# A decoder layer on eight cores: attention projections in three rounded passes, key weights split by quarters, the first context parts loaded a phase earlier, and the experts' biases by one-hot columns

## The chip, the cores and the metric

The kernel runs on the 8 cores of one Trainium2 chip, each with 2 of the 16 batch rows. The metric is the device time of the slowest core, in microseconds; lower is better. Nothing passes between the cores, so one core's trace tells the story: core 1, the slowest of the profiled execution.

## What is computed

One decoder layer in float32 (B = 2 per core, S = 56 tokens, so T2 = 112 rows; C = 256; 16 heads of 128; a context of 1500 rows for each batch row; 16 experts), cut to what matters:

```python
x = x + attn(layernorm(x))    # q, k, v = x @ W + b; rotary; masked scores; out = z @ W_O + b_O
x = x + xattn(layernorm(x), ctx)
#   core: quantised q, k, v of x (8 key groups), softmax, mix
#   xout: q of x against kx = LN(ctx @ w_k) of 1500 rows, softmax, times vx = ctx @ w_v
#   both quantised, then one projection wproj of [core, xout]
x = x + experts(layernorm(x)) # t @ gate, top 4 of 16; h = t @ w1[e] + b1[e];
#   act = a * sigmoid(1.702 a) * (b + 1); y = act @ w2[e] + b2[e]; sum over e of gate[e] * y
```

## The kernel before, in words

There are four phases on each core, and each engine runs its part of all four as one program: attention (`attention_phase`), cross (`cross_phase`: the core attention, and the queries for the context), context (`context_phase`) and experts (`expert_phase`). Semaphores alone tie the engines together. Inside a phase the order on each engine is a sorted list of steps; a step's place comes from tables of lags at the head of the phase (`A_...`, `X_...`, `C_...`), in units of one projection chunk or one context chunk. All DMAs of a phase are issued by SyncE in an order from the same tables. An engine takes its steps strictly in that order, so a wait holds everything behind it. TensorE and PE are one engine, VectorE is DVE, ScalarE is ACT, GpSimd is POOL, SyncE is SP.

**Rounded pairs.** A float32 matmul costs several passes. Where the kernel wants float32 accuracy for less, it keeps an operand as `hi` (rounded to the type fp32r by a ScalarE copy) and `lo` (VectorE or GpSimd: value minus `hi`) and adds three products: hi·hi, hi·lo, lo·hi. Before the change the keys, the context scores, the mixing and the experts' first layer work so; the attention projections do not: step `project` (L609 to L625) multiplies `xT` and `w` in float32 (L621, two `pe.matmul`, four MATMUL records in the trace), then adds the bias by a matmul of `sel` with `b_r` (L625). `sel` is a table of ones of 12 x 112 columns that ScalarE fills at L448.

**Attention phase.** There are 12 projection chunks (q, k, v of four heads, four times over). Beside them run the key units: the context's keys are only needed as a sum of squares per row. For each of 12 context parts (250 rows), `KeyUnits.split_hi` (ACT, L172) and `split_lo` (POOL, L186) split the part, and four units follow: `project` (PE, six matmuls, L218), `square` (ACT, L179), `sums` (DVE, L205); after each fourth unit `power` (POOL, L195 and L197) takes the root. 24 units are placed in the attention phase and 24 in the cross phase. They are TensorE's filler. The key weights come in two halves; per half DVE centres them (`key_centre`, L545 to L547), ACT rounds them (`key_hi`, L455), DVE subtracts (`key_lo`, L551).

**Cross phase.** x is normalised (POOL takes the root, L867), turned (L941), quantised, and 12 chunks are projected (L955). The last steps turn the row deviations (`rows_turn`, `rows_read`); SP stores them to DRAM and reads them back as `inv_dev`.

**Context phase.** 14 chunks of 128 query rows: score (L1385), soft (DVE, L1324), exp (ACT, L1226), scale (ACT, L1233), turn (L1393), `hi` (L1239) and `lo` (L1339), mix with the context (L1407). The context itself comes in parts of 3 x 125 rows: `load_C` (SP, L1182), `ctx_hi` (ACT, L1272) and `ctx_lo` (POOL, L1298). Its two buffers `stageC` lie in the buffers `sq` of the key units.

**Expert phase.** LN of x (POOL L1582), turn (L1645), `x_hi` (ACT, L1553), then per expert the hidden layer (six matmuls L1656, bias L1660), the gate (DVE), turn (L1666) and output (L1673). `w1` is loaded at L122, split by `w1_upper` (ACT, L127) and `w1_lower` (POOL and DVE, L134). The biases are loaded at L1533, after GpSimd has zeroed their buffer (L1577), rounded by ACT (L1550) and made a pair by POOL (L1586); ACT widens the selector `sel` (L1548).

Of the kernel before, what the change touches and what calls it, by code (L numbers as in the profile page):

```python
# [8 lines left out]
F32 = mybir.dt.float32  # L9
# [17 lines left out]
CH = 512  # L27
# [20 lines left out]
LO_ROW = 64  # L48
# [90 lines left out]
class KeyUnits:  # L139
# [120 lines left out]
def weights_there(pe, k, c):  # L260
    pe.wait_ge(k.w_loaded[c % NW], 16 * (c // NW + 1))
# [45 lines left out]
A_VALUES = 1.6  # L307
A_CHUNK_LAGS = {"copy": 0.6, "rotate": 1.09, "rotated": 1.92, "turn": 1.62, "turn_read": 2.06}
A_HEAD_LAGS = {"score": 2.76, "mask": 3.41, "sign": 3.65, "exp": 4.8, "sum": 5.86, "weigh": 5.74, "turn_w": 5.78, "turn_w_read": 6.56, "mix": 7.35, "mix_read": 8.95, "out": 9.99, "add": 11.26}
A_UNIT_LAGS = {"k_project": 0.02, "k_square": 0.81, "k_sums": 1.67}  # L310
A_UNIT_PARTS = ((14, 0.39, 12.14), (10, 12.45, 15.89))
A_POWER_LAG = 6.02

A_CONTEXT = {"key_centre": (-5.7, -0.43), "key_hi": (-0.86, 1.43), "key_lo": (-1.71, 2.86)}
A_SCALES = 6.4
A_PART_LAGS = {"ctx_hi": -3.0, "ctx_lo": -0.18}
A_TURN_KEYS = {"keys_turn": 5.45, "keys_turn_read": 5.65}

# [23 lines left out]
def attention_order():  # L342
# [1587 lines left out]
```

## Time and profile before

| | |
|---|---|
| three timed runs | 416.33, 428.83 and 429.26 us, median 428.83 |
| the profiled execution | 414.97 us |
| its span on core 1, first to last instruction | 413.2 us |
| spans of the eight cores | 404.1 to 413.2 us |
| share of the span busy: PE, DVE, ACT, POOL | 89%, 58%, 55%, 36% |
| chain that ended last: PE, DMA, DVE, ACT, POOL | 59%, 11%, 10%, 8%, 5% |

In the rows, times are microseconds from the span's start. "L218" is line 218 of the kernel before. `128x512` is partitions by elements. The bracket gives how long the engine had been idle before the row, and what ended that. "SPq" is SyncE's queue issuing a DMA. PEclk is the granted TensorE clock, 1.00 being 2.4 GHz and 0.50 the lower level of 1.2 GHz.

### The profile page before, as it was taken

Reading aid. Unit: us, or ns where it says so; the run is one execution under the profiler, and the core shown is the slowest. Engines: PE = TensorE matmul, PEld = TensorE weight load, DVE = VectorE, ACT = ScalarE, POOL = GpSimd, SP = SyncE. Lnnn points to the kernel's source line nnn. Section 1 sums busy time; section 2 is a strip of 40 time slices with the busy share of each in tenths; the row PEclk is TensorE's granted clock in tenths of the full one; section 3 lists DMA queues with packets and bytes.
Section 4 is the critical chain, followed back from the end, with each engine's and each line's share of the span. In section 5 each row is a group of like instructions: output and inputs, shape, how many; then the busy total and the mean of one; then the engine's idle time right before and its main releaser. Section 6 shows DMA issues by size and latency. Waiting matters only on the chain.

```text
span 413.2 us, 5748 instructions; the slowest of 8 cores (404.1 to 413.2 us)
## 1 busy us (share of the span) xinstructions
PE 367.8 (89%) x1943; PEld 293.7 (71%) x1943; DVE 240.4 (58%) x556; ACT 228.5 (55%) x452; POOL 147.2 (36%) x130
## 2 busy tenths in 40 slices
PE   3599999997999999878698999999999997188997
PEld 1257676875756666666577999997999897166775
DVE  2846757552674767842464366346336575469995
ACT  2434764731858765550876567456655755275652
POOL 1343648465446636700302012001310154355640
PEclk9799999998999999899899999999999999779999
DMA  6936243611652320005599423233650039999200
GB/s 139 346 90 209 46 186 95 234 51 26 144 161 104 103 102 0 2 1 130 124 192 229 142 76 112 76 75 76 190 187 1 29 102 301 300 333 348 75 2 11
DMA packets 21132, 53.20 MB, mean 129 GB/s; under 512 B 2816, under 2 KB 7888, under 8 KB 20976
## 3 DMA queue, kind: packets, MB, share of 16 engines
q1 hardware_dynamic: 21104, 52.84, 43.5%
q8 instruction: 16, 0.26, 0.3%
q14 instruction: 12, 0.10, 0.1%
HBM read 52.62 MB, written 0.21 MB: 128 GB/s over the span
## 4 chain that ended last, share of the span: by engine, by line
PE 59%; DMA 11%; DVE 10%; ACT 8%; POOL 5%; issue 4%; SPq 2%; DVEq 0%; ACTq 0%; POOLq 0%
PE banks L218 12%; PE banks L1407 10%; PE banks L1385 10%; DMA sq<-ctx_dram 6%; PE banks L1656 5%; PE banks L1393 3%; PE banks L955 3%; PE banks L621 3%; PE banks L1673 3%; POOL krs L197 2%; DMA stageT<-ctxT_dram 2%; DMA sq<-w_dram 2%; DMA d_b_raw<-b_dram 2%; PE banks L987 1%; ACT c_P L1226 1%
## 5 line engine op out<-in xcount | busy, mean ns | idle before, releaser
L1339 DVE TENSOR_TENSOR PT_lo<-banks,PT_hi 125x512 fp32r<-125x512 f32 x42 | 27.8, 684 | 37.1 <-ACT PT_hi L1239 37.0
L1239 ACT ACTIVATE PT_hi<-banks 125x512 fp32r<-125x512 f32 x42 | 24.1, 595 | 41.0 <-PE banks L1393 41.0
L1298 POOL TENSOR_TENSOR c_c_lo<-sq,c_c_hi 125x768 fp32r<-125x768 f32 x8 | 14.7, 1842 | 87.0 <-ACT c_c_hi L1272 87.0
L1407 PE MATMUL banks<-PT_hi,c_c_hi 125*128 125x256 f32 (+1 forms) x144 | 44.3, 307 | 0.2 <-issue 0.2
L205 DVE TENSOR_REDUCE kss<-sq 125x4 f32<-125x512 f32 x48 | 32.5, 681 | 18.7 <-ACT sq L179 18.5
L1407 PE MATMUL banks<-PT_lo,c_c_hi 125*128 125x256 f32 (+1 forms) x144 | 43.3, 300 | 0.0
L1407 PE MATMUL banks<-PT_hi,c_c_lo 125*128 125x256 f32 (+1 forms) x144 | 43.3, 300 | 0.0
L179 ACT ACTIVATE sq<-banks 125x512 f32<-125x512 f32 x48 | 28.7, 598 | 22.1 <-PE banks L218 22.1
L197 POOL TENSOR_TENSOR krs<-kss,mhalf 125x16 f32<-125x16 f32 x12 | 35.5, 2962 | 1.0
L1385 PE MATMUL banks<-cT_hi,q_hi 128*128 128x500 f32 x84 | 34.5, 411 | 0.6 <-ACT rows L233 0.6
L1393 PE MATMUL banks<-ident,c_P 128*125 128x128 f32 x168 | 25.4, 286 | 9.1 <-ACT c_P L1233 8.5
L1385 PE MATMUL banks<-cT_hi,q_lo 128*128 128x500 f32 x84 | 33.0, 393 | 0.0
L1385 PE MATMUL banks<-cT_lo,q_hi 128*128 128x500 f32 x84 | 32.9, 392 | 0.0
L1393 PEld LDWEIGHTS banks<-ident,c_P 128*125 128x125 f32 x168 | 22.8, 194 | 12.7 <-ACT c_P L1233 11.3
L1233 ACT ACTIVATE c_P<-c_P,c_rsum 128x500 f32<-128x500 f32 x42 | 28.4, 705 | 3.2 <-DVE c_rsum L1334 3.2
L1324 DVE CUSTOM_DVE_ANT_0 c_P<-banks,inv_dev 128x1500 f32<-128x1500 f32 x12 | 20.6, 1720 | 13.6 <-PE banks L1385 13.6
L1407 PEld LDWEIGHTS banks<-PT_hi,c_c_hi 125*128 125x128 f32 x144 | 27.2, 189 | 0.7 <-issue 0.4
L1407 PEld LDWEIGHTS banks<-PT_lo,c_c_hi 125*128 125x128 f32 x144 | 27.3, 190 | 0.5
L1407 PEld LDWEIGHTS banks<-PT_hi,c_c_lo 125*128 125x128 f32 x144 | 27.3, 189 | 0.0
L621 PE MATMUL banks<-w,a_xT 128*112 128x512 f32 x48 | 25.9, 667 | 1.0 <-DMA w<-w_dram 1.0
L218 PE MATMUL banks<-wk_hi,PT_hi 128*125 128x512 f32 x48 | 22.6, 471 | 2.0 <-POOL PT_lo L186 2.0
L218 PE MATMUL banks<-wk_hi,cT_hi 128*125 128x512 f32 x48 | 20.4, 424 | 4.4 <-DVE wk_lo L551 4.4
(297 smaller groups left out, 922.2 us busy)
## 6 DMA issues: line engine op xcount, KB each, us to landing
w<-w_dram SPq DMA_DIRECT2D x24, 512.0 KB, 6.4
d_w_raw<-w_dram SPq DMA_DIRECT2D x8, 512.0 KB, 9.1
d_w<-w_dram SPq DMA_DIRECT2D x16, 256.0 KB, 9.7
stageT<-ctxT_dram SPq DMA_DIRECT2D x15, 250.0 KB, 7.8
sq<-ctx_dram SPq DMA_DIRECT2D x8, 375.0 KB
stageT<-proj_w_dram SPq DMA_DIRECT2D x9, 256.0 KB, 5.1
spare<-attn_wo_dram SPq DMA_DIRECT2D x4, 512.0 KB, 6.6
sq<-w_dram SPq DMA_DIRECT2D x4, 512.0 KB, 10.5
```

Of the source, the lines that this page charges most:

```text
L179: act.activation(k.sq[u % 4], k.p_keys[u % 2][0:TT_C], ACT.Square, scale=float(D) ** -0.5).then_inc(k.k_squared, 1)
L197: pool.tensor_tensor(out, sums, half, ALU.pow).then_inc(k.k_powed, 1)
L205: dve.tensor_reduce(out, k.sq[u % 4], AX_X, ALU.add).then_inc(k.k_summed, 1)
L218: ins = pe.matmul(k.p_keys[u % 2][0:TT_C].rearrange("p g e -> p (g e)"), x[:, kc, t0:t0 + TT_C], w[:, kc, half * CH:(half + 1) * CH], star ...
L621: pe.matmul(k.pj[n % 2], xT[:, kc, :], k.w[n % NW][:, kc, :], start=kc == 0, stop=False)
L1233: act.mul(at, at, rsum[:, i % 4:i % 4 + 1]).then_inc(scaled, 1)
L1239: act.activation(k.PT_hi[0:TT_C, SLOT_OF[i], 4 * r:4 * r + 4, :], turned_at(i, r), ACT.Copy).then_inc(PT_hi_done, 1)
L1339: dve.tensor_tensor(k.PT_lo[0:TT_C, at[0], at[1], :], turned_at(i, r), k.PT_hi[0:TT_C, at[0], at[1], :].bitcast(F32), ALU.subtract).then_i ...
L1385: ins = pe.matmul(scores(i)[:, t, :], x[:, kc, b, m * QR:(m + 1) * QR], c[:, kc, :], start=n == 0, stop=n == len(terms) - 1)
L1393: ins = pe.transpose(turned_at(i, r)[:, a, :], P[i % 2][:, j * TT_C:(j + 1) * TT_C], k.ident[:])
L1407: ins = pe.matmul(mixed_at(n, kc), c[:, j, kc * 128:(kc + 1) * 128], p[0:TT_C, slots(n), j, :], start=j == 0 and t == 0, stop=j == NT_C - ...
L1656: pe.matmul(ph[e % NPH][:], x[:, kc, :], w[e % R1][:, kc, :], start=n == 0, stop=False)
```

## The change

1. **Attention projections.** x is turned into `x_hi` (ACT) and `x_lo` (DVE). Each weight chunk gets `w_hi` (ACT, into three places inside `q_lo`) and `w_lo` (DVE, written over the raw chunk). A projection is now six fp32r matmuls and the bias.
2. **Biases of the attention by one column.** `hot`, 48 x 16, is broadcast along the 112 rows in place of `sel`; ScalarE's fill of `sel` is gone; `b_raw` and `b_r` have 48 rows and not 112.
3. **Key weights by quarters.** Centre, hi and lo are done on 512 columns at a time, with semaphore counts per quarter, and the first unit of each half waits for each quarter just ahead of its matmul.
4. **Context parts 0 and 1** are issued in the cross phase, ahead of the second store of the rows, after a wait for the last sum of squares (`sq` is then free).
5. **Experts.** The three loads of the biases (rows 0, 16 and 32) are issued as soon as the mixing is done, ahead of `w1` of expert 2. No memset, no `sel`. ScalarE rounds expert 2's `w1` before it waits for x. GpSimd makes the biases' pair before the root of the LN and not behind it. TensorE does the biases of four experts ahead of the first hidden layer.
6. **The tables** of all phases have new values.

```diff
 def project(self, pe, u):
-        pe.wait_ge(k.cT_lo_done, n + 1)
-        if u < UNITS_N:
-            pe.wait_ge(k.wk_lo_done, half + 1)
+        first_of_half = u < UNITS_N and tile == 0
+        if not first_of_half:
+            pe.wait_ge(k.cT_lo_done, n + 1)
...
+            if first_of_half:
+                pe.wait_ge(k.wk_lo_done if w is k.wk_lo else k.wk_hi_done, KC * half + kc + 1)
+                pe.wait_ge(k.cT_lo_done if x is lo else k.cT_hi_done, n + 1)
...
+def weights_hi(act, k, c):
+    weights_there(act, k, c)
+    wait(act, k.projected, c - 2)
+    act.activation(k.w_hi(c), k.w[c % NW][:], ACT.Copy).then_inc(k.w_hi_done, 1)
+def weights_lo(dve, k, c):
+    dve.wait_ge(k.w_hi_done, c + 1)
+    dve.tensor_tensor(k.w_lo[c % NW][:], k.w[c % NW][:], k.w_hi(c).bitcast(F32), ALU.subtract).then_inc(k.w_lo_done, 1)
...
-A_UNIT_PARTS = ((14, 0.39, 12.14), (10, 12.45, 15.89))
+A_SPLITS = ((12, -0.87, 11.88),)
+A_UNIT_PARTS = ((16, 0.93, 11.71), (8, 11.88, 15.35))
...
-                        pe.matmul(k.pj[n % 2], xT[:, kc, :], k.w[n % NW][:, kc, :], start=kc == 0, stop=False)
+                        pe.matmul(k.pj[n % 2], x_hi[:, kc, :], k.w_hi(n)[:, kc, :], start=kc == 0, stop=False)
...
+                    for kc in range(KC):
+                        pe.matmul(k.pj[n % 2], x_lo[:, kc, :], k.w_hi(n)[:, kc, :], start=False, stop=False)
+                    pe.wait_ge(k.w_lo_done, n + 1)
+                    for kc in range(KC):
+                        pe.matmul(k.pj[n % 2], x_hi[:, kc, :], k.w_lo[n % NW][:, kc, :], start=False, stop=False)
...
-                    pe.matmul(k.pj[n % 2], sel[:, n, :], b_r, start=False, stop=True).then_inc(k.projected, 1)
+                    pe.matmul(k.pj[n % 2], k.hot[:, n:n + 1].to_broadcast([HOT, T2]), b_r, start=False, stop=True).then_inc(k.projected, 1)
...
 cross phase, sync, step "store"
+                    if n == B - 1:
+                        sp.wait_ge(k.k_summed, NU)
+                        for p in range(2):
+                            sp.dma_start(k.stageC[p], k.d_ctx[0, :, PC * p:PC * (p + 1), :]).then_inc(k.c_loaded[p], 16)
                     keys.store_rows(sp, n)
...
-C_CONTEXT = (0.73, 1.66, 3.38, 3.88, 9.59, 10.14, 10.86, 11.58)
+C_CONTEXT = (-1.67, 1.05, 2.45, 4.15, 7.48, 9.61, 10.22, 10.79)
...
 expert phase
             sp.wait_ge(k.mixed, MIX_STEPS * len(GROUPS))
+            for row in (0, E, LO_ROW):
+                sp.dma_start(b_raw[row:row + E, :], k.d_b1).then_inc(b_loaded, 16)
             load_w1(sp, k, EARLY)
...
-            act.wait_ge(sel_done, 2)
-            act.activation(sel[:], sel_rows[:].unsqueeze(2).to_broadcast([128, E, T2]), ACT.Copy).then_inc(sel_ready, 1)
-            act.wait_ge(b_loaded, 64)
+            act.wait_ge(b_loaded, 32 + 48)
             act.activation(b_r[:], b_raw[:], ACT.Copy).then_inc(b_copied, 1)
+            upper(EARLY)
             act.wait_ge(x_turned, 3)
...
-            pool.memset(b_raw[:], 0.0).then_inc(b_zeroed, 1)
...
+            pe.wait_ge(b_ready, 2)
+            for e in range(NPH):
+                hidden_bias(e)
             pe.wait_ge(x_hi_done, KC)
             hidden_layer(0)
```

Three places show what the tables and the code move. The first is VectorE at the start of the attention phase, from the key weights on. `spare_52` holds the raw key weights (and later the rotated halves), `w_lo_55` to `w_lo_57` the new weight parts. Before:

```order
L545 TENSOR_REDUCE a_w_mean<-spare_52 128x8
L546 TENSOR_SCALAR a_w_mean<-a_w_mean 128x8
L547 TENSOR_TENSOR spare_52<-spare_52,a_w_mean 128x2x512
L551 TENSOR_TENSOR wk_lo<-spare_52,wk_hi 128x2x512
L545 TENSOR_REDUCE a_w_mean<-spare_52 128x8
L546 TENSOR_SCALAR a_w_mean<-a_w_mean 128x8
L547 TENSOR_TENSOR spare_52<-spare_52,a_w_mean 128x2x512
L567 TENSOR_TENSOR tok<-spare_51,tables 112x512
```

The same place now, from the second quarter's centring to the second weight part:

```order
L572 TENSOR_TENSOR spare_52<-spare_52,a_w_mean 128x512
L578 TENSOR_TENSOR wk_lo<-spare_52,wk_hi 128x512
L565 TENSOR_TENSOR a_x_lo<-banks,a_x_hi 128x224
L578 TENSOR_TENSOR wk_lo<-spare_52,wk_hi 128x512
L277 TENSOR_TENSOR w_lo_55<-w,q_lo 128x1024
L570 TENSOR_REDUCE a_w_mean<-spare_52 128x4
L571 TENSOR_SCALAR a_w_mean<-a_w_mean 128x4
L572 TENSOR_TENSOR spare_52<-spare_52,a_w_mean 128x512
L570 TENSOR_REDUCE a_w_mean<-spare_52 128x4
L571 TENSOR_SCALAR a_w_mean<-a_w_mean 128x4
L572 TENSOR_TENSOR spare_52<-spare_52,a_w_mean 128x512
L277 TENSOR_TENSOR w_lo_56<-w,q_lo 128x1024
```

Projection 0, which waited for nothing on VectorE but x, now waits for `w_lo_55`, which stands behind both halves of `wk_lo`; projection 1 waits for `w_lo_56`, behind two quarters of centring.

The second place is ScalarE where the context phase begins: `rows` is the last step of the cross phase, `c_c_hi` the rounding of a context part, `c_P` the weights (L1226 and L1264 exp, L1233 and L1271 scale). Before:

```order
L233 ACTIVATE rows<-banks 96x125
L1272 ACTIVATE c_c_hi<-sq 125x768
L1226 ACTIVATE c_P,c_esum<-c_P,c_ebias 128x1500
L1233 ACTIVATE c_P<-c_P,c_rsum 128x500 x2
L1239 ACTIVATE PT_hi<-banks 125x512
L1233 ACTIVATE c_P<-c_P,c_rsum 128x500
L1272 ACTIVATE c_c_hi<-sq 125x768
```

Now:

```order
L236 ACTIVATE rows<-banks 96x125
L1310 ACTIVATE c_c_hi<-sq 125x768 x2
L1264 ACTIVATE c_P,c_esum<-c_P,c_ebias 128x1500
L1271 ACTIVATE c_P<-c_P,c_rsum 128x500 x2
L1277 ACTIVATE PT_hi<-banks 125x512
```

A part's rounding still stands ahead of the first exp, now two of them; what has moved is the load that they wait for.

The third place is GpSimd where the expert phase begins: `q_lo<-sq` are the lower parts of experts 0 and 1, `d_b_r` the biases, `d_rstd` the root of the LN, `q_lo<-w_raw_late` expert 2. Before:

```order
L134 TENSOR_TENSOR q_lo<-sq,q_hi 128x512 [waits w1_hi_done] x2
L1577 MEMSET d_b_raw 128x512 [waits context_out_done]
L1580 TENSOR_TENSOR d_sel_rows<-ident 128x16 [waits c_added]
L1582 TENSOR_TENSOR d_rstd<-d_ve,mhalf 112x2 [waits ln_var]
L1586 TENSOR_TENSOR d_b_r<-d_b_raw,d_b_r 64x512 [waits d_b_copied,ln_rstd]
L134 TENSOR_TENSOR q_lo<-w_raw_late_5_53,q_hi 128x512 [waits w1_hi_done,b_ready]
```

Now:

```order
L134 TENSOR_TENSOR q_lo<-sq,q_hi 128x512 [waits w1_hi_done] x2
L1612 TENSOR_TENSOR d_b_r<-d_b_raw,d_b_r 16x512 [waits w1_lo_done_pool,d_b_copied]
L1615 TENSOR_TENSOR d_rstd<-d_ve,mhalf 112x2 [waits ln_var,b_ready]
L134 TENSOR_TENSOR q_lo<-w_raw_late_5_53,q_hi 128x512 [waits w1_hi_done,ln_rstd]
```

Two small steps are gone, and the biases' subtraction stands ahead of the root that x waits for.

## Rows read from the trace of the kernel before

**Rows 1.** Waits of PE: who was waited for, us in total, times, longest
```profile
PE banks L1393 <- ACT c_P L1233: 8.5, 6, 4.8
PE banks L1656 <- ACT d_x_hi L1553: 6.3, 1, 6.3
...
PE banks L218 <- POOL PT_lo L186: 2.0, 1, 2.0
```
**Rows 2.** Busy time by stretch: PE, PEld, DVE, ACT, POOL, PEclk, DMA share, GB/s
```profile
17.00:60.00 43.00, 42.31 (x180) 27.75 (x179) 26.55 (x48) 23.03 (x47) 17.75 (x16) 0.95 0.49 157
60.00:94.00 34.00, 33.14 (x170) 25.82 (x168) 20.85 (x35) 17.67 (x39) 22.96 (x19) 1.00 0.37 116
```
**Rows 3.** Chain that ended last, early attention phase: start, duration, what
```profile
28.02 1.39 PE banks L218 x6
29.41 1.72 PE banks L621 x4
```
**Rows 4.** Timeline of the start: ACT, DVE and PE
```profile
12.51 0.62 ACT L172 ACTIVATE cT_hi<-stageT 128x500 fp32r<-128x500 f32 x1 [6.06 <-DMA stageT<-ctxT_dram]
13.04 1.06 ACT L455 ACTIVATE wk_hi<-spare 128x1024 fp32r<-128x1024 f32 x1
...
14.12 1.32 DVE L551 TENSOR_TENSOR wk_lo<-spare,wk_hi 128x1024 fp32r<-128x1024 f32 x1 [1.12 <-ACT wk_hi L455]
15.37 1.21 DVE L545 TENSOR_REDUCE a_w_mean<-spare 128x8 f32<-128x1024 f32 x1
...
15.59 0.76 PE L218 MATMUL banks<-wk_hi,cT_hi 128*125 128x512 f32 x1 [4.40 <-DVE wk_lo L551]
...
27.79 0.47 PE L218 MATMUL banks<-wk_hi,cT_hi 128*125 128x512 f32 x1
```
**Rows 5.** A group of DVE by line, 17 to 94 us: xcount, busy, mean ns, idle before
```profile
L567 DVE TENSOR_TENSOR tok<-spare,tables 112x512 f32<-112x512 f32 x8 | 8.9, 1116 | 7.8 <-ACT spare L462 7.8
```
**Rows 6.** Timeline of POOL between the attention and the cross phase
```profile
94.26 2.93 POOL L197 TENSOR_TENSOR krs<-kss,mhalf 125x16 f32<-125x16 f32 x1
...
97.16 1.15 POOL L186 TENSOR_TENSOR PT_lo<-stageT,PT_hi 128x500 fp32r<-128x500 f32 x1
```
**Rows 7.** Timeline where the context phase begins
```profile
173.59 2.94 POOL L197 TENSOR_TENSOR krs<-kss,mhalf 125x16 f32<-125x16 f32 x1
...
187.15 11.84 SPq L1182 DMA_DIRECT2D sq<-ctx_dram  x3
...
192.53 0.21 DVE L1330 TENSOR_SCALAR c_ebias<-qb,c_mx 128x1 f32<-128x1 f32 x1
...
195.90 0.84 ACT L1272 ACTIVATE c_c_hi<-sq 125x768 fp32r<-125x768 f32 x1 [10.10 <-DMA sq<-ctx_dram]
196.64 1.53 ACT L1226 ACTIVATE c_P<-c_P,c_ebias 128x1500 f32<-128x1500 f32 x1
...
199.26 2.07 PE L1393 MATMUL banks<-ident,c_P 128*125 128x128 f32 x8 [4.82 <-ACT c_P L1233]
```
**Rows 8.** PE alone by stretch, same columns, behind the wait of 4.8 us
```profile
199.30:202.00 2.70, 2.70 (x11) 0.50 0.22 46
```
**Rows 9.** Timeline where the expert phase begins: ACT, DVE, POOL, PE
```profile
361.54 0.63 ACT L1550 ACTIVATE d_b_r<-d_b_raw 128x512 fp32r<-128x512 f32 x1 [5.43 <-DMA d_b_raw<-b_dram]
...
356.94 1.29 DVE L134 TENSOR_TENSOR q_lo<-sq,q_hi 128x512 fp32r<-128x512 f32 x2
...
354.33 0.72 POOL L1582 TENSOR_TENSOR d_rstd<-d_ve,mhalf 112x2 f32<-112x2 f32 x1
362.31 1.28 POOL L1586 TENSOR_TENSOR d_b_r<-d_b_raw,d_b_r 64x512 fp32r<-64x512 f32 x1 [7.26 <-ACT d_b_r L1550]
...
355.81 0.64 PE L1645 MATMUL banks<-ident,d_xn 112*128 112x112 f32 x2 [3.33 <-DVEq L295]
362.71 1.19 PE L1656 MATMUL banks<-q_hi,d_x_hi 128*112 128x512 f32 x2 [6.27 <-ACT d_x_hi L1553]
```
**Rows 10.** DMA issues from 343.2 to 344.5 us: xcount, KB each, us to landing
```profile
w_raw_late<-w_dram SPq DMA_DIRECT2D x2, 512.0 KB, 9.5
```

More of the change, by code:

```diff
@@ L347, in attention_order @@
         steps += [(times[UNITS_N * n] + lag, name, n) for name, lag in A_PART_LAGS.items()]
+    for c, at in enumerate(spread(*A_SPLITS)):
+        steps += [(at, "weights_hi", c), (at + A_SPLIT_LAG, "weights_lo", c)]
     for i in range(HC):
@@ L1078, in context_loads @@
     steps = [(i - C_DEVIATION_LEAD, "deviations", i) for i in range(2, NCHUNK)] + [(C_WV, "values", 0)]
-    for name, times in (("context", C_CONTEXT_LOADS), ("again", C_AGAIN_LOADS), ("projection", spread(*C_PROJECT_LOADS))):
-        steps += [(time, name, n) for n, time in enumerate(times)]
+    for name, times, first in (("context", C_CONTEXT_LOADS, 2), ("again", C_AGAIN_LOADS, 0), ("projection", spread(*C_PROJECT_LOADS), 0)):
+        steps += [(time, name, first + n) for n, time in enumerate(times)]
     return in_order(steps)
@@ L1555, in scalar @@
                 act.mul(xT[:, kc, :], turned_at[0][:, kc, :], k.vec[:, V_NW + kc:V_NW + kc + 1]).then_inc(xT_done, 1)
-            for e in range(EARLY, 2 + AHEAD):
+            for e in range(EARLY + 1, 2 + AHEAD):
                 upper(e)
@@ L1646, in tensor, with hidden_bias @@
             ins.then_inc(x_turned, 1)
+            def hidden_bias(e):
+                pe.matmul(ph[e % NPH][:], k.hot[:, e:e + 1].to_broadcast([HOT, T2]), b_r[:], start=True, stop=False)
             def hidden_layer(e):
@@ L1655, in hidden_layer @@
                         pe.wait_ge(x_ready, 1)
-                    pe.matmul(ph[e % NPH][:], x[:, kc, :], w[e % R1][:, kc, :], start=n == 0, stop=False)
-                if e == 0:
-                    pe.wait_ge(b_ready, 2)
-                    pe.wait_ge(sel_ready, 2)
-                pe.matmul(ph[e % NPH][:], sel[:, e, :], b_r[:], start=False, stop=True).then_inc(hidden, 1)
+                    ins = pe.matmul(ph[e % NPH][:], x[:, kc, :], w[e % R1][:, kc, :], start=False, stop=n == len(terms) - 1)
+                ins.then_inc(hidden, 1)
             def turn(e):
@@ L1750, in decoder_layer @@
         k.rsm = sb(whole, "rsm", [128, 2 * NH])
+        k.hot = sb(whole, "hot", [HOT, E], F32R)
         k.mhalf = sb(whole, "mhalf", [128, 2 * G])
@@ L1806, in decoder_layer @@
                 k.in_scale, k.in_rec = sb(heads, "in_scale", [128, 4, KC]), sb(heads, "in_rec", [128, 4, KC])
-                k.w = ring(heads, "w", NW, [128, KC, CH])
+                k.w, k.w_lo = [], []
+                for j in range(NW):
+                    start["w"] = -(-nc.sbuf_base // 32) * 32
+                    k.w += [sb(heads, f"w{j}", [128, KC, CH])]
+                    k.w_lo += [nc.alloc_sbuf_tensor_at(f"w_lo{j}", [128, KC, CH], F32R, offset=start["w"])]
+                hi_in_q = [k.q_lo[:].rearrange("p k b s -> p (k b s)")[:, CH + j * KC * CH:CH + (j + 1) * KC * CH] for j in range(3)]
+                k.w_hi = lambda c: hi_in_q[c % 3].rearrange("p (k n) -> p k n", k=KC)
                 k.wkT = sb(heads, "wkT", [128, G, KC, 128])
```

180 lines of the change are left out of this document (92 added, 88 removed).

## The prediction

> **What bounds the kernel now.** I read the busy shares first: PE 89% of a span of 413.2 us. Then the waits of PE [rows 1], which are few and long. The reader is to see that PE is the bound nearly everywhere, and that its lost time sits in a handful of places: 4.4 us for the first key weights [rows 4], 2.0 for a context part between the attention and the cross phase, 4.8 where the context phase begins (one of the six waits of 8.5), 6.3 where the experts begin. The stretches [rows 2] say the same of the attention phase: PE is busy 75.5 of 77 us, DVE 47.4, ACT 40.7. So an edit pays either where it shortens PE's own work in a full stretch, or where it ends one of those waits sooner; work added to DVE and ACT pays nothing and costs nothing as long as it is early enough.
>
> Last the clock. Behind the wait of 4.8 us PE stood at the lower of its two levels, 1.2 GHz, for 2.7 us [rows 8]: a long idle time is paid for twice.
>
> **The change, part by part.** All sums are against the profiled execution, 414.97 us (span 413.2 us and 1.8 us around it).
>
> *The start (edits 1, 2, 3).* PE cannot do units before the first context part is rounded (12.51 us), and that is DMA's time; I leave it there. Before, ACT then did one half of the key weights (1.06 us), DVE `wk_lo` (1.32 us), and the first unit began at 15.59 with projection 0 already done [rows 4]. Now ACT does quarter 0 (an estimate of 0.55, half of 1.06), `w_hi` of chunk 0 (1.06, the same shape), quarter 1, then `w_hi` of chunk 1. So `w_hi` 0 ends near 14.8 and quarter 1 near 15.4; DVE ends the second `wk_lo` quarter near 16.0 and `w_lo` 0 (1.3 us, the shape of L551) near 17.3. Projection 0 and unit 0 are then done at about 21.2, against 18.28 for the unit alone before, 2.9 us later. But the next steps catch up: centring two quarters (3.0 us) and `w_lo` 1 bring projection 1's last pair to 21.6, the unit behind it ends near 24.2 against 23.1, and `tok` and the two `wk_lo` quarters let unit 3 begin at 28.3 against 27.79 [rows 4]. Cost: +0.5 us. Bounds: 1 us sooner, if the quarters let a matmul start early; 3 us later, if x, which is now issued behind 512 KB of weights, or a load comes late.
>
> The fill of `sel` (ScalarE, ahead of x) went on while PE waited for x; its removal counts nothing. The bias stays one matmul of 512 columns, and its column of `hot` is as cheap as its block of `sel`.
>
> *Projections in a full stretch.* Four records of L621 take 1.72 us; six fp32r matmuls of the same 512 columns take 1.39 us [rows 3] (a unit is just that). Saved: 0.33 us each. The first three chunks are inside the start above. The other nine give 9 x 0.33 = 3.0 us. Added: nine `w_hi` (9.5 us of ACT) and nine `w_lo` (about 11.7 us of DVE), beside 36.3 us and 29.6 us of idle time in the same 77 us [rows 2]. This cover is ample on average, not at each place: `w_lo` of chunk c stands only 0.4 chunk ahead of its projection at first and 0.3 behind the projection's place at the end, so I charge 0.6 us of new waits. Term: -2.4 us, bounds -3.0 (no new wait) and +5 (at each of nine PE waits for half of a held-up `w_lo`, 0.9).
>
> A price for the held-up `w_lo`: the product `tok` (L567, both operands in SBUF, 512 columns) has a mean of 1.12 us [rows 5], where half of L551's 1.32 us, for twice the columns, is 0.66 [rows 4]. It is held up by 0.46 us on average while GpSimd works. Nine `w_lo` then add 4.1 us to DVE and stay covered.
>
> Here a rule of the Trainium skill speaks against the change. SBUF — State Buffer, Who interferes with whom, says that a VectorE instruction with two SBUF inputs and a GpSimd instruction that reads SBUF exclude each other, the later one blocking until the first is through. Taken to its end, with the 2.93 us of a root [rows 6] for each, nine `w_lo` would add 26 us and DVE would be full (rival D); by the mean of L567 they add 4.1. I go by the row, which is an average over such meetings.
>
> *Between attention and cross.* PE waited 2.0 us for `PT_lo` at 97.16, which stood behind three roots of 2.93 us [rows 1, 6]. In the new order two roots stand there, so the split can come 3.2 us sooner and this wait ends. Next late is x itself: three of the units that filled the time up to the first cross projection (11 behind the last output, now 8) are moved, and ScalarE's first scaled x comes after 31 squares where the projection follows unit 32. I keep 1.7 of the 2.0 (bounds -2.5 and +1).
>
> *Cross phase.* Same 24 units, same chunks, other lags: 0, within 1 us either way. The two context loads are issued when the last sum is done, behind all weights, so nothing waits behind them that was early before.
>
> *Context phase begins (edit 4).* The exp of chunk 0 had its input at 192.74 (192.53 + 0.21) but stood behind a part's rounding, and that behind a DMA issued at 187.15; it ran at 196.64 [rows 7]. The two parts are now issued after the last sum, which the last root at 173.59 shows to be done, and not at 187.15. Both roundings (1.7 us) end before 188, and exp starts near 192.75: 3.9 us sooner, of which PE keeps 3.8 (its wait of 4.82 leaves 1.0). At the higher clock the stretch to 202 also loses its 2.7 us at half speed: 1.35 us less. And SP, which stood at L1182 for 11.84 us until `c_lo` 0 was done, is free to issue the deviations of chunk 3 and the key parts of the second batch row sooner; for the waits of PE that follow I take 0.6 us. Term: -5.8; bounds -7.5 and -2.
>
> *Steady part and its tail* (232 to 352 us). New lags, the same instructions: 0, bounds -1 and +1.5.
>
> *Experts (edits 2, 5).* `x_hi` could not run before the biases were rounded at 361.54, though x was turned at 355.81 + 0.4 [rows 9]. The biases' loads now go some 11 us sooner. What is late next: GpSimd's subtraction for the biases (1.28 us in the trace [rows 9]; 16 rows are as long as 64) stands ahead of the root, where two small steps stood (0.7 us), so the root and all behind it come 0.65 us later. PE then also needs DVE's lower part of expert 0, which ended at 357.6 (half of 1.29 behind 356.94): 358.25 now. Hidden layer 0 begins there and not at 362.71: 4.4 us. Four bias matmuls move into the idle time, the first of them 0.43 us long; 0.5 of that shows. ScalarE's `w_hi` of expert 2, now ahead of x, needs a load that took 9.5 us from 343.2 or later [rows 10], so 353.8 with the biases before it, then 1.06 us: 354.9, before 356.9, no cost. If it lands 3 us later it costs 1. Term: -4.9, bounds -5.8 and -2.5.
>
> **Sum:** +0.5 - 2.4 - 1.7 + 0 - 5.8 + 0 - 4.9 = -14.3, so 414.97 - 14.3 = 400.7 us, 3.4% less. The profiled execution is near the shortest timed run (416.33); the median of the three is 428.83, 3.3% above it. If the changed kernel's median falls among runs like the two long ones, it would read 400.7 x 1.033 = 414.1.
>
> **Rivals.**
>
> *A. Waits are replaced, not removed.* In the context phase a context part's place is taken by deviations (the first key part is now loaded ahead of those of chunk 2), and with the experts by `w1`. For it: all loads share one queue, and a `w1` took 9.5 us to land [rows 10]. Against: SP loses its stall of 11.84 us, and the loads that moved are small. Half of both terms goes: +5.4, so 406.1 us.
>
> *B. Slower: the weight split sits in the path.* `w_hi` is queued on ACT behind a square, which PE releases just ahead of the projection; then the square (0.62, by the rounding of 500 columns), `w_hi` 1.06 and a held-up `w_lo` of 1.3 + 0.46 follow one another, less the four matmuls (0.93) that need only `w_hi`: 2.5 us for each of 12 projections, 29.5 us. The other terms give -11.9, so 414.97 - 11.9 + 29.5 = 432.6. It eats the gain from 1.0 us per projection on, and makes the kernel 2% slower from 1.7. Against it: about 30 us of idle time on both engines, and three places for `w_hi`, so that ACT may run ahead.
>
> *C. The loads in the cross phase do nothing*: SP stands at another step until 187, as the wait for the last sum or for the last weights ends late. The last root at 173.59 [rows 7] speaks against it. Then -5.8 goes: 406.5 us.
>
> *D. VectorE fills up in the attention phase*: 47.4 + 11.7 + 26 = 85 us of DVE for 77, 8 us late where the sum has -2.4: 414.97 - 11.9 + 8 = 411.1. The mean of L567 speaks against it. The rule named above would make it so.
>
> **Chances.** The forecast, 397 to 404: 0.65. More than that, below 397: 0.08. A or C, alone or in part, 404 to 410: 0.20, a third of it within 2% of before. D: 0.03, within 2%. B: 0.04, half of it slower by over 2%, the rest shared. About 2% is what a measurement of this kernel can tell from no change. So faster 0.87, same 0.11, slower 0.02. The range: the low end takes the good bounds of most terms (-20.5 us, 394.5); the high end takes in rivals A and C and the reading among long runs, 415.0.
>
> **What would show it.** Right: PE waits about 1 us before the first transposes of the context phase and runs them at full clock; hidden layer 0 begins 6 us or less after the turned x needs it, with ACT's biases long done; L621's 48 records are gone for 72 of 0.39 us; `w_lo` is seldom what PE waits for. Wrong: PE waits by `w_lo` of over 5 us in all; ScalarE still idle before the context's rounding; a wait on `w1` in place of that for the biases; unit 3 later than 31 us.

## The result, and the profile after

The changed kernel takes 411.13 us as the median of 20 runs, and its ratio to the kernel before is 0.993, with a 95% interval of 0.991 to 0.995. So it is 0.7% faster, 3 us, where the prediction had 3.4% and 14.3 us. (The ratio leaves out disturbed runs, 11 of the 20 of the kernel before, all of 426.9 us or more, and one of the changed kernel's 20, so the plain median of before, 427.04 us, isn't the one to compare with.) The profiled execution took 410.81 us, 4.2 less than the one of before; its slowest core is core 5, with a span of 409.0 us, and the spans of the eight go from 402.3 to 409.0.

Where the 4.2 us are is read from the starts of the same matmuls in both timelines, core 1 before and core 5 after:

| start of | before | after | gained since the row above |
|---|---|---|---|
| unit 3 (the fourth key unit) | 27.8 | 30.5 | -2.7 |
| the last output matmul of the attention | 96.0 | 99.1 | -0.4 |
| the first scores of the context phase | 186.1 | 184.2 | +4.9 |
| the first transposes of the weights | 199.3 | 195.1 | +2.3 |
| the first output of the context phase | 238.5 | 231.2 | +3.2 |
| the turned x of the experts | 355.8 | 349.1 | -0.6 |
| hidden layer 0 | 362.7 | 351.6 | +4.4 |
| the first expert's output | 375.6 | 366.1 | -1.6 |
| the end | 413.2 | 409.0 | -5.3 |

The reader is to see that the kernel is 11.1 us ahead at hidden layer 0 and gives 6.9 of that back by the end, in a phase whose work had got no longer by the diff.

The table compares one core with one core. From the last output of the attention to the turned x both kernels do the same matmuls, so the spread over the eight cores tells how firm its rows are: up to the first scores 88.7 to 90.2 us before and 85.1 or 85.2 after, from there to the first output of the context phase 50.1 to 52.7 and 45.4 to 47.0, from there to the turned x 117.3 to 120.5 and 117.2 to 120.9. The -0.6 of the last of these is scatter.

The waits of PE after, against [rows 1]:

```profile
PE banks L634 <- DVEq L558: 8.4, 1, 8.4
PE banks L648 <- ACT q_lo L271: 5.5, 1, 5.5
PE banks L1674 <- DVEq L311: 4.1, 1, 4.1
PE banks L1431 <- ACT c_P L1271: 2.8, 4, 1.0
...
PE banks L1697 <- DVE d_act_f L1664: 1.3, 1, 1.3
```

The waits for `c_P` have fallen from 8.5 to 2.8 us, and that for `x_hi` (6.3) is gone. The first two rows are the start, and together they are 13.9 us, where before it was 5.4 for x, 1.0 for a weight chunk and 4.4 for `wk_lo`, 10.8 in all.

Busy time by stretch after, against [rows 2]:

```profile
17.00:60.00 43.00, 42.45 (x188) 29.93 (x188) 40.35 (x60) 28.39 (x51) 23.31 (x20) 1.00 0.48 154
60.00:94.00 34.00, 33.75 (x179) 26.77 (x177) 24.07 (x41) 22.12 (x46) 21.58 (x17) 1.00 0.42 132
```

VectorE went from 26.6 to 40.4 us in the first 43, and PE still waits for nearly nothing.

The context phase begins like this now, against [rows 7] (SPq, DVE, ACT, PE):

```profile
174.36 0.74 SPq L819 DMA_DIRECT2D sq<-ctx_dram  x2
...
192.25 0.21 DVE L1368 TENSOR_SCALAR c_ebias<-qb,c_mx 128x1 f32<-128x1 f32 x1
192.50 1.55 ACT L1264 ACTIVATE c_P<-c_P,c_ebias 128x1500 f32<-128x1500 f32 x1 [7.06 <-DVE c_ebias L1368]
...
195.13 0.70 PE L1431 MATMUL banks<-ident,c_P 128*125 128x128 f32 x4 [0.97 <-ACT c_P L1271]
```

The exp follows its input at once, PE's wait is 0.97 us, and the clock behind it is 1.00 where it was 0.50 [rows 8]:

```profile
195.00:198.00 3.00, 2.87 (x19) 1.00 1.03 145
```

And the start of the experts, against [rows 9] (POOL, PE):

```profile
345.10 1.26 POOL L1612 TENSOR_TENSOR d_b_r<-d_b_raw,d_b_r 16x512 fp32r<-16x512 f32 x1
...
346.76 0.70 POOL L1615 TENSOR_TENSOR d_rstd<-d_ve,mhalf 112x2 f32<-112x2 f32 x1 [0.40 <-DVEq L308]
...
349.06 0.64 PE L1674 MATMUL banks<-ident,d_xn 112*128 112x112 f32 x2 [4.09 <-DVEq L311]
349.63 2.04 PE L1678 MATMUL banks<-d_b_r,hot 48*112 48x512 f32 x4
...
351.60 1.19 PE L1690 MATMUL banks<-q_hi,d_x_hi 128*112 128x512 f32 x2
```

These two places look as the prediction had them. What it had not is one row in the steady part of the experts. PE's timeline of one expert in the kernel before:

```profile
386.31 1.03 PE L1673 MATMUL banks<-d_w,d_aT 128*112 128x256 f32 x4
386.99 0.81 PE L1656 MATMUL banks<-q_hi,d_x_hi 128*112 128x512 f32 x2
387.63 0.63 PE L1656 MATMUL banks<-q_lo,d_x_hi 128*112 128x512 f32 x2
388.11 0.63 PE L1656 MATMUL banks<-q_hi,d_x_lo 128*112 128x512 f32 x2
388.57 0.40 PE L1660 MATMUL banks<-d_b_r,d_sel 128*112 128x512 f32 x1
388.81 0.35 PE L1666 MATMUL banks<-ident,d_act_f 112*128 112x112 f32 x2
389.00 1.03 PE L1673 MATMUL banks<-d_w,d_aT 128*112 128x256 f32 x4
```

and after:

```profile
376.44 1.03 PE L1704 MATMUL banks<-d_w,d_aT 128*112 128x256 f32 x4
377.40 0.48 PE L1678 MATMUL banks<-d_b_r,hot 48*112 48x512 f32 x1
377.81 0.48 PE L1690 MATMUL banks<-q_hi,d_x_hi 128*112 128x512 f32 x1
...
379.31 0.36 PE L1697 MATMUL banks<-ident,d_act_f 112*128 112x112 f32 x2
379.50 1.03 PE L1704 MATMUL banks<-d_w,d_aT 128*112 128x256 f32 x4
```

Read the starts, not the durations: these overlap, each matmul begins before the one ahead of it has ended. From output to output an expert took 389.00 - 386.31 = 2.69 us, and takes 379.50 - 376.44 = 3.06. The four output matmuls need 0.96 us until the bias may start, where they needed 0.68 until the next matmul. So 0.28 us are lost ahead of the bias, and the rest, 0.09, is in the pair of matmuls behind it (the comparison with e1 below shows that); in no list of waits is there a row for either. The attention has it too; a projection at full clock with its bias, PE after, core 0:

```profile
44.44 0.62 PE L652 MATMUL banks<-q_lo,a_x_lo 128*112 128x512 f32 x2
44.90 0.61 PE L655 MATMUL banks<-w_lo,a_x_hi 128*112 128x512 f32 x2
45.45 0.48 PE L659 MATMUL banks<-q_lo,hot 48*112 48x512 f32 x1
45.86 0.66 PE L699 MATMUL banks<-ident,spare 128*128 128x128 f32 x4
46.27 0.48 PE L221 MATMUL banks<-wk_hi,cT_hi 128*125 128x512 f32 x1
```

### The profile page after: what moved, and what is told of

Its sections match the earlier page's. It is cut to its first block, busy times and chain, and to the rows that moved or that the text cites. A ratio compares the mean times of both kernels' runs of the same rounds, so it can differ in the third digit from the quotient of the medians.

```text
span 409.0 us, 5846 instructions; the slowest of 8 cores (402.3 to 409.0 us)
## 1 busy us (share of the span) xinstructions
PE 372.8 (91%) x1967; PEld 295.3 (72%) x1967; DVE 267.3 (65%) x577; ACT 238.1 (58%) x464; POOL 148.0 (36%) x128
## 4 chain that ended last, share of the span: by engine, by line
PE 75%; DVE 11%; ACT 7%; DMA 4%; issue 2%; POOL 1%; SPq 0%; DVEq 0%; POOLq 0%; ACTq 0%
PE banks L221 14%; PE banks L1423 12%; PE banks L1445 11%; PE banks L1690 6%; PE banks L1431 4%; PE banks L993 4%; PE banks L1704 3%; DMA stageT<-proj_w_dram 2%; DMA spare<-ctx_wk_dram 2%; ACT c_P L1264 2%; PE banks L1678 2%; PE banks L690 2%; PE banks L655 2%; PE banks L652 1%; PE banks L648 1%
## 5 line engine op out<-in xcount | busy, mean ns | idle before, releaser
L1377 DVE TENSOR_TENSOR PT_lo<-banks,PT_hi 125x512 fp32r<-125x512 f32 x42 | 27.8, 685 | 33.1 <-ACT PT_hi L1277 33.0
L1271 ACT ACTIVATE c_P<-c_P,c_rsum 128x500 f32<-128x500 f32 x42 | 29.0, 709 | 3.2 <-DVE c_rsum L1372 3.2
L1264 ACT ACTIVATE c_P<-c_P,c_ebias 128x1500 f32<-128x1500 f32 x14 | 21.7, 1548 | 12.7 <-DVE c_ebias L1368 12.7
L993 PE MATMUL banks<-w,b_xq 128*112 128x512 f32 x48 | 22.7, 595 | 1.7 <-ACT b_xq L847 0.9
```

The lines of the kernel that those rows point to most:

```text
L993: ins = pe.matmul(k.pj[n % 2], xq[:, X_SOURCE[kind], kc, :], k.w[(NA + n) % NW][:, kc, :], start=kc == 0, stop=kc == KC - 1)
L1264: act.activation(P[i % 2][:], P[i % 2][:], ACT.Exp, scale=SCALE, bias=ebias[:, i % 2:i % 2 + 1], accum_out=esum[:, i % 4:i % 4 + 1]).then_ ...
L1271: act.mul(at, at, rsum[:, i % 4:i % 4 + 1]).then_inc(scaled, 1)
L1377: dve.tensor_tensor(k.PT_lo[0:TT_C, at[0], at[1], :], turned_at(i, r), k.PT_hi[0:TT_C, at[0], at[1], :].bitcast(F32), ALU.subtract).then_i ...
```

## The experiments

The bias matmul changed in two ways at once: its stationary operand (`hot`, where it was `sel`) is one column read 112 times, and it has 48 rows where it had 112 (attention) and 128 (experts). Theory R says that the rows cost the time, theory C the column. "Ratio" is always to the kernel before, with its 95% interval; "span" is that of the slowest core in the profile.

**e1, the column kept, 80 rows.** Constants and sizes only:

```diff
-LO_ROW, HOT = 32, 48
+LO_ROW, HOT, ROWS = 32, 48, 80
-pe.matmul(..., k.hot[:, n:n + 1].to_broadcast([HOT, T2]), b_r, ...)
+pe.matmul(..., k.hot[:, n:n + 1].to_broadcast([ROWS, T2]), b_r, ...)
-            for row in (0, E, LO_ROW):
+            for row in range(0, ROWS, E):
```

> The changed kernel; the one-hot columns and the bias rows of both phases get 80 rows in place of 48, the added rows of the columns all zero. The result stays the same; 32 rows more are filled with zeros (attention) or copies of the biases that meet zero weights (experts, 2 more DMAs). Theory R (rows): the bias matmul is dear because its 48 rows stand among matmuls of 112 to 128 rows, so that PE stops ahead of it and behind it; with 80 rows it takes 0.24 us from start to start as in the kernel before, an expert takes 2.69 us and not 3.06, a projection with its bias 1.65 and not 2.0. In all 9 x 0.37 (attention) + 11 x 0.37 (experts) + about 1 at the start = 8.4 us less than the changed kernel, about 402 in the profile. Theory C (column): it is dear because one column of `hot` is read 112 times as the stationary operand; then nothing changes, 410 to 411 us.

Ratio 0.975 (0.971 to 0.979), span 401.5 us. PE in the experts of e1:

```profile
388.01 1.03 PE L1704 MATMUL banks<-d_w,d_aT 128*112 128x256 f32 x4
388.69 0.58 PE L1678 MATMUL banks<-d_b_r,hot 80*112 80x512 f32 x1
389.11 0.39 PE L1690 MATMUL banks<-PT_hi,d_x_hi 128*112 128x512 f32 x1
```

The bias starts 0.68 us behind the first output matmul (0.96 in the changed kernel), and an expert takes 2.69 us (385.32 to 388.01 for the outputs). Theory R holds, theory C falls: 32 rows more, all of weight zero, made the kernel 7.5 us faster.

**b48, the other way round:** the kernel before, its blocks kept, but only 48 rows read.

```diff
-pe.matmul(ph[e % NPH][:], sel[:, e, :], b_r[:], start=False, stop=True)
+pe.matmul(ph[e % NPH][:], sel[0:48, e, :], b_r[0:48], start=False, stop=True)
```

> The kernel before; its bias matmuls read only 48 rows of the selector blocks and of the biases (the lower parts now in rows 32 to 47), still as blocks of 112 columns and still as the last matmul of each group. Theory R: each bias costs 0.35 to 0.4 us more, 9 in the attention phase's full stretch, 3 at the start in part, 12 to 16 with the experts: 8 to 10 us slower than before, with the extra time around L625 and L1660 alone. Theory C: the same time as before, within 1 us.

Ratio 1.023 (1.019 to 1.027), 9.4 us slower than before. PE:

```profile
393.49 0.62 PE L1656 MATMUL banks<-q_hi,d_x_lo 128*112 128x512 f32 x2
394.05 0.48 PE L1660 MATMUL banks<-d_b_r,d_sel 48*112 48x512 f32 x1
394.46 0.32 PE L1666 MATMUL banks<-ident,d_act_f 112*128 112x112 f32 x1
```

The pair ahead of it takes 0.56 us from start to start, not 0.46, the bias 0.41, not 0.24, and the transposes behind it 0.24, not 0.19. The stretch from unit 3 to the last output of the attention is 70.9 to 71.0 us on every core where it was 68.2, for 9 biases: 0.31 us each. From the first expert's output to the start of the last matmul it is 38.0 to 38.2 for 34.5, for 11 biases: 0.32 to 0.34 each.

**e8, 64 rows:** e1 with `ROWS = 64`.

> e1 with 64 rows in the one-hot columns and the bias rows in place of 80. If what counts is whether a matmul uses at most half of the 128 rows among matmuls that use more, this is as dear as 48 rows: 3.05 us for an expert, 410 to 411 us. If the cost falls with the number of rows that are unused, it lies between, 2.85 us for an expert.

```profile
386.72 1.03 PE L1704 MATMUL banks<-d_w,d_aT 128*112 128x256 f32 x4
387.68 0.48 PE L1678 MATMUL banks<-d_b_r,hot 64*112 64x512 f32 x1
...
389.77 1.03 PE L1704 MATMUL banks<-d_w,d_aT 128*112 128x256 f32 x4
```

3.05 us for an expert, ratio 0.992 (0.988 to 0.995): 64 rows are as dear as 48, 80 as cheap as 128. It is a step and not a slope. The Trainium skill has a rule that fits (TensorEngine Tiling (Array Packing), Key Properties): changing the tiling mode, not just the tile, drains TensorE; and by the same page of the Trainium skill (Performance Considerations, When to Use Tiling) row tiling is for contractions of up to 64 rows. The trace agrees as far as it goes: time is lost ahead of the bias and behind it, at 48 and at 64 rows and not at 80. The mode itself stands in no row.

**e3, e4, e5: the start.** Each is e1 with the first n projections done as before the change, in float32 from the weights as loaded; n is 1, 12 and 3.

```diff
+NF = 3
+                    if n < NF:
+                        for kc in range(KC):
+                            pe.matmul(k.pj[n % 2], xT[:, kc, :], k.w[n % NW][:, kc, :], start=kc == 0, stop=False)
+                    else:
...
-                if step == "weights_hi":
+                if step == "weights_hi" and n >= NF:
```

> e1 with projection 0 alone done as before the change: two float32 multiplications from the weights as loaded, by a float32 copy of x; so it needs neither w_hi 0 nor w_lo 0. Theory S (start): the start lost time because PE waits 5.5 us for ScalarE's rounding of weights that were on the chip at 7 us, and then does projection 0 ahead of unit 0; now projection 0 lies in that wait, unit 0 begins at 15.5 to 16.5 (19.5 in the changed kernel) and unit 3 at 27.5 to 28.5 (30.5), 2 to 3 us less than e1. Rival: the start is bound by the key weights' quarters and by the later w_hi 1 and w_lo 1; unit 0 begins earlier, but unit 3 gains less than 0.7 us.

> e1 with all twelve attention projections done as before the change (two float32 multiplications each, no w_hi and no w_lo for them); all the rest of e1 stays. If the three rounded passes are worth 0.33 us each where PE is full, and their splits are hidden, this is 9 x 0.33 = 3.0 us slower than e3 in the attention phase (from unit 3 to the last output). If the passes' gain was eaten by waits for w_hi and w_lo, the same stretch is within 0.7 us of that of e3.

> e1 with the first three projections of the attention phase done in float32 as before the change, the other nine in three rounded passes. Theory S (start; after e3 and e4): w_hi and w_lo of all the chunks that lie before unit 3 delay the start, not that of chunk 0 alone; then unit 3 begins at 25.5 to 27.5 as in e4, and the stretch from unit 3 to the last output takes 66.5 to 67.5 us as in e1 (68.2 in e4): 1 to 2 us less than e4, about 396 to 397 in the profile. Rival W: with PE 3 us earlier, w_lo 3 and 4 and `tok` come too late, PE waits for DVE in the attention phase 1.5 us more than in e1, and the time is that of e4, 398.

| | ratio | span | unit 3 starts (median of 8 cores) | from there to the last attention output |
|---|---|---|---|---|
| before | | 413.2 | 26.7 | 68.2 |
| changed | 0.993 (0.991 to 0.995) | 409.0 | 28.9 | 68.5 to 68.7 |
| e1 | 0.975 (0.971 to 0.979) | 401.5 | 29.8 | 66.5 to 68.1 |
| e3 | 0.972 (0.967 to 0.978) | 402.3 | 28.5 | 66.5 to 68.1 |
| e4 | 0.971 (0.967 to 0.975) | 398.1 | 26.0 | 68.2 |
| e5 | 0.968 (0.963 to 0.972) | 398.7 | 26.8 | 66.1 to 68.1 |

e3 missed its forecast: unit 0 came much sooner (13.3 for 18.5 in e1), but unit 3 only 1.3 us. It isn't projection 0 alone. e4 and e5 settle it: without the splits of the first three chunks unit 3 starts 3.0 us sooner than in e1, where it was before the change. How firm the 3.0 is, e6 and e7 below tell: their starts are e1's, and unit 3 has medians of 28.9 and 29.7 there, so the splits cost 2 to 3 us. The change also brings x 3 us later (PE's first matmul starts at 5.3 to 6.1 us before and at 7.8 to 9.0 in e4 and e5) and splits the key weights by quarters; e4 keeps both, and its unit 3 starts at 26.0 for 26.7 before, so together they don't make the start late. What the quarters are worth alone, no run shows.

The last column shows the passes' worth with PE full: e4's 68.2 against 66.5 on the cores of e1 with the fewest waits, which still wait 0.7 us more (0.55 of that for `w_lo`); so 2.4 us for nine projections, 0.27 each. On four other cores of e1 waits of 1.2 us for `tok` take the place of that for `w_lo` or come on top, and 0.5 us of the 1.7 or nearly all of it is gone. So in e1 edit 1 takes 2 to 3 us at the start and gives back 0.1 to 1.7 in the stretch; e5 keeps the gain and drops the cost. Two more forecasts missed: e4's stretch is at most 1.7 us longer than e3's, not 3.0, and e5, which was to be 1 to 2 us below e4, can't be told apart from it by its times.

**e9: what is left of the start.** In e5 PE waits again at 18.9, for `tok`:

```profile
21.82 0.60 PE L674 MATMUL banks<-ident,tok 112*128 112x112 f32 x4 [2.91 <-DVE tok L605]
22.26 2.65 PE L655 MATMUL banks<-w,a_xT 128*112 128x512 f32 x4
```

```diff
-A_CONTEXT = {"key_centre": (-8.82, -8.72, -0.3, -0.0), "key_hi": (-1.19, -0.24, 1.22, 1.6), ...
+A_CONTEXT = {"key_centre": (-8.82, -8.72, 1.76, 1.77), "key_hi": (-1.19, -0.24, 1.78, 1.79), ...
```

> e5 with the centring and rounding of the second half of the key weights (two quarters) moved behind the first rotated chunk on VectorE and ScalarE. In e5 PE waits 2.9 us at 18.9 for `tok` 0, which stands on VectorE behind 3.6 us of centring, and works at 1.2 GHz behind that wait until 26.5. Theory V (VectorE's order sets the start once the splits are gone): the wait for `tok` 0 falls to under 0.5 us, the next wait is that of unit 2 for the quarters, 1 to 2 us, and unit 3 begins 1 to 2.5 us sooner than in e5 (26.8 as the median of the cores): 1 to 2 us less, 397 in the profile. Rival: the quarters are then so late for unit 2 that PE waits the 2.9 us there instead; the same time as e5 within 0.7 us.

The wait for `tok` is gone, but unit 2 now waits for the square behind the later quarters (1.37 us), and unit 3 starts at 26.2 for 26.8. Ratio 0.968 (0.964 to 0.973), that of e5: the wait was moved, as the rival had it.

**e6: edit 4 undone** (on e1): the two context parts loaded and rounded where they were.

```diff
-C_CONTEXT = (-1.67, 1.05, ...
+C_CONTEXT = (0.73, 1.66, ...
-C_CONTEXT_LOADS = (0.41, ...
+C_CONTEXT_LOADS = (-0.4, 0.08, 0.41, ...
-                    if n == B - 1:
-                        sp.wait_ge(k.k_summed, NU)
-                        for p in range(2):
-                            sp.dma_start(k.stageC[p], k.d_ctx[0, :, PC * p:PC * (p + 1), :]).then_inc(k.c_loaded[p], 16)
```

> e1 with the first two context parts of the context phase loaded and rounded where they were before the change (issued at the start of the context phase, not behind the last sum of the cross phase). If the early load is what brought the exp forward, PE waits 4 to 5 us once at the first transposes (1.0 in the changed kernel), falls to the lower clock behind it, and the time is 4 to 6 us above e1. If the loads in the cross phase do nothing and other moves of the order made the gain, the stretch from the first scores to the first transposes stays at 10.5 to 11 us and the time within 1 us of e1.

Ratio 0.986 (0.980 to 0.993), 1.1% or 4.5 us above e1. ACT and PE of e6, and the clock behind:

```profile
192.70 0.84 ACT L1306 ACTIVATE c_c_hi<-sq 125x768 fp32r<-125x768 f32 x1 [9.52 <-DMA sq<-ctx_dram]
193.45 1.53 ACT L1260 ACTIVATE c_P<-c_P,c_ebias 128x1500 f32<-128x1500 f32 x1
...
196.06 1.22 PE L1427 MATMUL banks<-ident,c_P 128*125 128x128 f32 x4 [4.22 <-ACT c_P L1267]
```

```profile
196.00:200.00 4.00, 3.94 (x17) 0.62 0.59 135
```

**e7: edit 5's order undone** (on e1): the experts' biases loaded behind expert 5's `w1`, their lower part made behind the root, `w_hi` of expert 2 behind x.

```diff
-            for row in range(0, ROWS, E):
-                sp.dma_start(b_raw[row:row + E, :], k.d_b1).then_inc(b_loaded, 16)
             load_w1(sp, k, EARLY)
...
                 if e == EARLY + 3:
+                    for row in range(0, ROWS, E):
+                        sp.dma_start(b_raw[row:row + E, :], k.d_b1).then_inc(b_loaded, 16)
```

> e1 with the experts' biases loaded where they were before the change (behind the w1 of expert 5), their lower parts made by GpSimd behind the root, and w_hi of expert 2 behind x. If the biases' late landing set the start of hidden layer 0, PE waits 2 to 6 us more between the last transposes of x and the experts (how much differs by core, as before the change), less 0.7 us for the root that comes sooner: 2 to 4 us above e1. If PE's lower clock or w1 sets that start anyway, within 1 us of e1.

Ratio 0.984 (0.979 to 0.989), 0.9% or 3.6 us above e1; the two intervals just touch, but the times that they go by, 406.3 to 408.8 us, are all above e1's, 402.7 to 403.3:

```profile
PE banks L1677 <- POOL d_b_r L1614: 5.8, 1, 5.8
PE banks L1673 <- DVEq L311: 3.2, 1, 3.2
```

The root's wait is 0.9 us shorter (3.2 for 4.1), the wait for the biases is back, and hidden layer 0 starts 4.9 to 8.3 us behind the turned x, by core, where it is 2.1 in e1.

## Why the prediction was wrong, step by step

**The step that failed: the bias, which the sum has at nothing, as it "stays one matmul of 512 columns, and its column of `hot` is as cheap as its block of `sel`".** The column is as cheap (e1). I looked at the columns alone and never at the rows, 48 for 112 and 128, though the diff has both numbers, and a matmul of 48 rows costs 0.31 to 0.37 us more each time. With 80 rows the changed kernel is e1: 7.5 us less by the spans, 0.018 of 413, so 7.3 us, by the times. That is most of the missing 10; the start has the other 3 (e5 against e1: 0.968 for 0.975, intervals that overlap by 0.001, and 398.7 for 401.5 as spans). It falls where the table shows the losses: the experts (11 biases of 0.37 from the first output on, 4.1 of the 5.3 us), and the attention's full stretch, which gained nothing although the passes had become cheaper.

**The start, +0.5, measured +2.7**, inside its bounds of 3 but near their end. ScalarE and VectorE came when the prediction said: `w_hi` 0 was there at 14.4, `w_lo` 0 at 17.6 for 17.3. What it missed is what comes then. It let unit 3 follow from VectorE's chain, at 28.3 ("the next steps catch up"). But from 17.6 on PE has no wait at all on core 5 up to unit 3 at 30.5: PE itself is the chain, with the projection that before lay in its idle time. It also works at the lower clock for longer: its fp32r matmuls of 512 columns start 0.43 us apart, not 0.23, until about 24, before the change until 21.3. There was nothing left to catch up in. By the medians of the eight cores the start lost 2.2 us (28.9 for 26.7), and e4 and e5 show that the splits of the first three chunks are the whole cost.

**The full stretch of projections, -2.4, measured +0.4.** The passes' part was nearly right: 0.27 us each (e1 against e4) for 0.33, and 0.7 us of new waits for 0.6, on the cores without the wait for `tok`. In the changed kernel there is no new wait in this stretch, and its 9 biases took the rest: e1 has the same stretch up to 2.1 us shorter. On four cores of e1 it is 0.5 to 1.5 us longer than on the other four, by the waits for `tok`.

**Boundary and cross phase, -1.7 and 0, measured -4.9 together.** The wait of 2.0 for `PT_lo` [rows 1] is gone, as forecast, and so is one of 1.9 us behind the last cross projection (at 168.7 before), in the phase that I put at 0 within 1. What the sum left out is the clock behind these two waits. PE alone from the last output of the attention to the first scores, before and after (us, PE busy, matmuls, PEclk, DMA share, GB/s):

```profile
96.00:186.00 90.00, 82.58 (x382) 0.96 0.25 74
99.10:184.20 85.10, 79.70 (x382) 1.00 0.29 87
```

The same 382 matmuls keep PE busy for 2.9 us less, because before it ran at 1.2 GHz from 99.8 to 103.2 and from 171.5 to 174.9, and now nowhere in this stretch; only the other 2.0 us are idle time. Cores 1, 2 and 4 had both slow stretches before and gained about 5 us here, the other five had the first alone and gained 3.6. The step holds in sign and was mis-sized. No run took these moves alone, so which of the new lags ends the second wait stays open.

**The context phase's beginning, -5.8, measured -2.3 up to the first transposes and -3.2 from there to 238.5 (before), -5.5 in all.** The exp starts 0.25 us behind the start of its input, PE's wait is 1.0, the clock behind it 1.00: each as said. That PE gained 2.3 us there and not the 3.8 of the sum is the clock ahead of it, on core 5:

```profile
184.20:187.90 3.70, 3.67 (x9) 0.54 0.58 113
```

Five of the eight cores now do their first scores at 1.2 GHz, which none did before. On the other three (2, 3 and 6) it is 9.4 us from the first scores to the first transposes, 3.8 less than the 13.2 of core 1 before. Undoing edit 4 cost 4.5 us (e6), so the early load is the cause, and rival C is out.

**Steady part and tail, 0, measured +0.6** with the root, which the prediction put down at 0.65 to the experts.

**The experts, -4.9, measured +2.5.** Hidden layer 0 came 4.4 us sooner relative to the turned x, to the tenth of what was forecast, and e7 shows that the biases' place does it. The tenth is luck, though. The prediction let hidden layer 0 wait for VectorE's lower part of expert 0, 2.4 us behind the turned x, and that part is there after 1.8 (half of 1.29 behind 350.19):

```profile
350.19 1.29 DVE L134 TENSOR_TENSOR q_lo<-sq,q_hi 128x512 fp32r<-128x512 f32 x2
```

What fills the time until 351.60 are the four biases themselves, 2.0 us at the lower clock, which the prediction had counted as a gain of 0.5. And two terms were missing. One is the 0.37 us an expert. The other is the clock: PE waits for the first gated hidden layer (1.30 us at 361.7), then runs at 1.2 GHz on core 5 until 368.8, a second slow stretch in the experts' layers that no core had before the change:

```profile
362.00:369.00 7.00, 6.79 (x18) 0.52 0.97 337
```

Four of the eight cores were spared that (core 3 has 0.87 as the mean of the 20 us behind its turned x, core 5 has 0.68), and from the turned x to the end core 5 takes 59.9 us and core 3 56.7. This is about half of the 6.7 us between the slowest core and the fastest, core 6; the other 3.6 they are apart at the turned x already.

A third thing the prediction read too well: 6.3 us of waiting for `x_hi` [rows 1] is core 1's, the slowest. On the eight cores before the change hidden layer 0 stood 2.8 to 6.9 us behind the turned x. It is 2.5 on all of them now, so most cores gained 0.3 to 2.6 us there and not 4.4; a program's time is that of the slowest core, and which one that is changes with such a term.

**VectorE against GpSimd.** The prediction took 0.46 us for a held-up `w_lo` and not the 26 us of rival D. The trace bears that out:

```profile
L277 DVE TENSOR_TENSOR w_lo<-w,q_lo 128x1024 fp32r<-128x1024 f32 x12 | 16.4, 1366 | 5.1 <-ACT q_lo L271 5.1
```

1366 ns on average, where the median is 1.22 us: 0.15 us each. The exclusion that the Trainium skill describes (SBUF — State Buffer, Who interferes with whom) is seen in single rows, as the `w_lo` of 1.77 us at 20.55, beside two products of GpSimd. Beside a root it is not seen:

```profile
59.89 1.22 DVE L277 TENSOR_TENSOR w_lo<-w,q_lo 128x1024 fp32r<-128x1024 f32 x1
58.85 3.31 POOL L197 TENSOR_TENSOR krs<-kss,mhalf 125x16 f32<-125x16 f32 x1
```

This `w_lo` began and ended while the root was running and took no longer for it, and so did all eight on the eight cores that met a root and nothing else of GpSimd (1.21 to 1.22 us). By that page of the Trainium skill each would have waited for the root; the measurement decides, and rival D's price of a root's length had no ground here.

**Rivals.** B (the weight split in the path of every projection) did not come: no projection behind the first waits for `w_lo` in the changed kernel. (Its steps add up to 2.51 us, so to 30.1 for 12 projections and 433.2 us, not 29.5 and 432.6.) D gave 411.1 us, which is nearly the measured time, but its mechanism is not there. None of the rivals named the one that was there. With both misses taken out, e5 stands at 0.968 of before; the forecast was 400.7 of 414.97, or 0.966.

## What to carry to other kernels

Where a diff changes the shape of a matmul, compare all three of its sizes, and price what stands ahead of it and behind it from start to start: a matmul of 64 rows or fewer among matmuls of more took 0.31 to 0.37 us more here, at most 0.1 of it in its own duration and none in a list of waits, and filling it up with zero rows to 80 gave it all back. Work that is cheaper where the engine is full can be dear at the start, where the dearer form lay in idle time; do the first chunks the old way. And read a wait on all cores before its gain is booked, as the slowest core's is the longest of them.

## What the runs showed that I had not expected

In the attention at full clock a bias matmul of 80 rows takes 0.23 us from start to start and one of 48 rows 0.41, with 0.1 more ahead of it and 0.05 behind it; between 64 and 80 rows it is a step. PE's clock behind a short wait differs between cores that do the same work: in the changed kernel's first 20 us of the experts its mean was 0.68 on core 5 and 0.87 on core 3, which is worth some 3 us at the end. And a VectorE subtraction with two operands in SBUF took 1.22 us inside a root of GpSimd as it did alone, but up to 1.77 us beside GpSimd's products.
